# A fused adaLN block with attention and a routed FFN: weight chunks split at another place of the pair step, and FFN rows ahead of splits

## The edit

ScalarE's two chunks go from behind the copy of k (KT) to ahead of the second modulation (H2T). VectorE's go from the end of the step to ahead of the low half of the hidden rows (HL). In the FFN, VectorE does `rows` of slot t-3 ahead of `split` of slot t-1 in each turn, not behind it.

```diff
@@ ScalarE, step @@
                     nc.scalar.activation(AM[:, :, TOK:SEQ], psS.rearrange("p (b c) -> p b c", b=2)[:, :, TOK:SEQ],
                                          ACT.Copy).then_inc(am_side, 1)
+                if weights is not None:
+                    act.wait_ge(ws_ready, 4)
+                    weights_high(weights[1], weights[0])
                 if has(r):
 
                     ge(act, xn2_turned, r + 1)
...
                     last.then_inc(kt_ready, 1)
-                if weights is not None:
-                    act.wait_ge(ws_ready, 4)
-                    weights_high(weights[1], weights[0])
                 if has(p):
                     ge(act, v_done, p + 1)
@@ VectorE, step @@
                                                    op0=ALU.max, op1=ALU.add).then_inc(sig_ready, 1)
+                if weights is not None:
+                    weights_low(2 * weights[1], weights[0])
                 if has(r):
 
                     ge(dve, hi_ready, r + 1)
...
                     last.then_inc(var_ready, 1)
-                if weights is not None:
-                    weights_low(2 * weights[1], weights[0])
@@ VectorE, FFN @@
-            ffn_loop(dve, ((-1, split, False), (-3, rows, True)), mix)
+            ffn_loop(dve, ((-3, rows, True), (-1, split, False)), mix)
```

## What the kernel has to compute

```python
mod = (silu(c) @ wmod).reshape(32, 6, 1, 128)
sa, ca, ga, sb, cb, gb = (mod[:, k] for k in range(6))
ga, gb = ((2 * (g >= 0) - 1) * maximum(abs(g), 0.25) for g in (ga, gb))
h = layernorm(x) * (1 + ca) + sa
# linear attention: sigma = elu + 1 of q and k (32 wide); a causal local part, and a
# part read from a given memory; both are normalised, gated and projected by w_o
x = x + ga * attention(h)
h = layernorm(x) * (1 + cb) + sb
# FFN: 8 experts, 128 -> 512 -> 128, exact gelu, the best 2 per token by softmax gate
x = x + gb * moe_ffn(h)
```

## The kernel as it stood

| | before |
|---|---|
| median of 3 runs | 810.93 us (807.05 to 812.1) |
| the profiled execution | 804.24 us, span 802.3 us |
| busy, PE / DVE / ACT / POOL | 417.3 / 440.9 / 333.3 / 290.7 us |

### One profiled run, no edit

The page is one execution under the profiler, slowest core; times in us unless marked ns, Lnnn a source line. Parts: engine busy times, 40 slices in busy tenths (PEclk is TensorE's granted clock), DMA queues, the critical chain, the costliest instruction groups (busy, mean ns, idle before and its releaser), DMA issues.

```text
span 802.3 us, 14898 instructions
## 1 busy us (share of the span) xinstructions
PE 417.3 (52%) x4184; PEld 348.2 (43%) x4185; DVE 440.9 (55%) x1035; ACT 333.3 (42%) x746; POOL 290.7 (36%) x344
## 2 busy tenths in 40 slices
PE   5444773400076500546299999211599935887000
PEld 4334662400065400435099998000498814675000
DVE  7888888301188501655078888010499914666713
ACT  3444884210187210443066765000366603456621
POOL 3281000777300575028600003777000172431773
PEclk9766886655588655668589999555699966798555
DMA  9940334211235211303134334221133322331622
GB/s 236 308 133 1 104 123 126 77 51 52 85 114 156 60 51 40 106 27 93 59 73 93 98 92 111 66 56 52 43 93 97 94 76 56 88 90 51 186 69 65
DMA packets 129680, 73.19 MB, mean 91 GB/s; under 512 B 53744, under 2 KB 122992, under 8 KB 129392
## 3 DMA queue, kind: packets, MB, share of 16 engines
q1 hardware_dynamic: 121456, 56.02, 25.5%
q0 software_dynamic: 8192, 16.79, 7.2%
HBM read 21.75 MB, written 34.90 MB: 71 GB/s over the span
## 4 chain that ended last, share of the span: by engine, by line
PE 40%; issue 28%; DVE 15%; another core or an unknown queue 5%; ACT 5%; POOL 4%; DVEq 1%; DMA 1%; ACTq 1%; SPq 0%; POOLq 0%
PE psA L1160 17%; PE psA L1148 8%; POOL ROW L493 4%; PE psV L1148 4%; PE psH L1148 4%; DVE ATT L753 2%; PE psH L1057 2%; DVE stats L692 2%; PE psA L1066 1%; DVE w_bound L928 1%; PE psA L1068 1%; DVE X L825 1%; PE psA L1067 1%; ACT ATT L589 1%
## 5 line engine op out<-in xcount | busy, mean ns | idle before, releaser
L493 POOL DMA_INDIRECT ROW<-slot_out,POS x128 | 131.6, 1028 | 259.7 <-DMA slot_out<-VP 166.7
L482 POOL DMA_INDIRECT slot_rows<-ROW,POS x128 | 127.7, 998 | 194.1 <-DVE EXPT L903 156.0
L1160 PE MATMUL psA<-WST,ATT 128*128 x2040 | 155.9, 227 | 68.7 <-issue 66.6
L1160 PEld LDWEIGHTS psA<-WST,ATT 128*128 128x128 f16 x2040 | 132.2, 101 | 90.1 <-issue 82.9
L967 DVE TENSOR_SCALAR ATT<-ATT,f_scales 128x1024 f16<-128x1024 f32 x85 | 63.9, 752 | 166.4 <-remote 133.1
L637 ACT ACTIVATE ATT<-psA,b1T,f_scales 128x256 f32<-128x256 f32 x172 | 83.0, 562 | 141.2 <-issue 63.8
L969 DVE SCALAR_TENSOR_TENSOR ATT<-ATT,f_scales 128x1024 f16<-128x1024 f32 x85 | 109.1, 1284 | 3.0
L1148 PE MATMUL psA<-WT,WST 128*128 128x256 f16 x516 | 72.0, 287 | 12.6 <-issue 7.8
L637 ACT ACTIVATE ATT<-psV,b1T,f_scales 128x256 f32<-128x256 f32 x84 | 42.8, 560 | 75.1 <-PE psH L1148 49.2
L1057 PE MATMUL psH<-ident,ATT 128*128 128x128 f32 x64 | 15.1, 379 | 94.2 <-DVE ATT L753 76.5
L1148 PEld LDWEIGHTS psA<-WT,WST 128*128 x516 | 49.8, 102 | 24.8 <-issue 17.4
(11 more groups left out here) (197 smaller groups left out, 723.7 us busy)
## 6 DMA issues: line engine op xcount, KB each, us to landing
slot_out<-VP SPq DMA_DIRECT2D x85, 128.0 KB
slot_rows<-zero SPq DMA_DIRECT2D x9, 1024.0 KB, 5.4
X<-in_x SPq DMA_DIRECT2D x8, 512.0 KB, 7.0
WST<-in_W SPq DMA_DIRECT2D x2, 2048.0 KB, 14.9
WST<-WT SPq DMA_DIRECT2D x16, 256.0 KB
out<-X SPq DMA_DIRECT2D x16, 256.0 KB
slot_rows<-ROW,POS POOLq DMA_INDIRECT x128
GA<-gate_rows SPq DMA_DIRECT2D x1, 2048.0 KB, 9.6
```

The source lines that it names most:

```text
L482: nc.gpsimd.indirect_dma_start(xg[g], bass.IndirectOffsetOnAxis(ap=POS[:, k * TILES + t:k * TILES + t + 1], axis=0), ROW[:, t * 2 * D:(t + ...
L493: nc.gpsimd.indirect_dma_start(YG[:, o:o + D], None, yg[g], bass.IndirectOffsetOnAxis(ap=POS[:, i:i + 1], axis=0)).then_inc(gathered[c % 2 ...
L1160: last = mm(psD[k % 2][:, h * D:(h + 1) * D], a[:, k % 2, i:i + TOK], W2S[:, ds(e * 2 * FF + b * FF + m * D, D)], start=(m == 0 and c == 0 ...
```

## Expected

The prediction took the dependent ring to bound the looped steps and TensorE the FFN. Eight steps at 0.65 us gave 5 us, two routings about 0.8 us each, 6.5 us in all: 804.5 us, range 797 to 812 us.

## On the chip

Faster: a run takes 1.6% less time than it did.

| | before | after |
|---|---|---|
| median | 811.51 us (4 runs, 807.05 to 813.06) | 797.92 us (4 runs, 797.08 to 799.29) |
| the profiled execution | 804.24 us | 797.57 us, span 795.8 us |
| ratio | | 0.9837, 95% interval 0.9809 to 0.9866 |

The change makes the kernel 13.6 us faster by the medians. The two profiled executions differ by only 6.7 us, because the trace of before is of a quick execution. A second trace of the kernel before was therefore taken; it is of one of 811.89 us, near the median.

What follows compares the result with a forecast made beforehand.

Steps and rivals of the forecast that it cites:

- within 1%: Whole kernel: the outcome that the time changes by no more than 1% either way, chance 0.56.
- a ring of dependent work: Looped steps: ScalarE's second norm, VectorE's XN2, TensorE's transposes, ScalarE's H2T and onward; chunks hold 1.33 and 1.41 us.
- 0.65 us a looped step: Looped steps: estimated gain per step left after VectorE's delays, put at 0.5 to 0.9 us.
- Eight steps: Looped steps: the estimated gain of 0.65 us counted over eight of them, 5 us.
- 0.8 us more ahead of two routing stages: Last looped step ahead of each of two routings: VectorE's tail goes, about 0.8 us more each.
- the routing's term: Ahead of a routing stage: about 0.8 us gained as the last looped step loses VectorE's tail.
- The other end of VectorE's chunks: End of the looped step: VectorE's chunks stand 1.41 us in the ring, ahead of the next mask product.
- the gain shifts everything behind it: Behind the steps: scatters wait for the routing, so the 6.5 us should shift the rest earlier, not vanish.
- in the FFN I expect nothing: FFN: no gain from VectorE's order, TensorE being busy 79.08 of 80 and 39.87 of 40 us.
- The feared rival: Stretch with mixing: VectorE stalls 0.3 us in each of 40 slots, gain eaten, 817 us; no separate chance.

## Review

### Why the prediction was right in direction and too small

The forecast was 804.5 us from 810.93, a gain of 6.5 us; measured was 797.92 us against 811.51, a gain of 13.6 us. The range of 797 to 812 us held it, near its lower edge, and "within 1%", held likeliest, was not what came.

**The main cause.** In the looped steps of the attention part two weight chunks were being split in a ring of dependent work, 1.33 us on ScalarE and 1.41 us on VectorE, while both engines idled 0.8 to 1.3 us elsewhere in the same step. Moved into these waits they cost little: two steps ahead of the first scatter fell from 10.0 and 10.6 us to 9.2 and 9.3 us. Both chunk moves alone, with the FFN as it was, brought the kernel to 801.84 us against 810.98, ratio 0.9878 (0.981 to 0.9946): 9.1 of the 13.6 us. The new order of VectorE's work in the FFN, alone, brought 3.9 us.

**The step that was mis-sized: 0.65 us a looped step.** In the two steps named it was 1.0 us (10.3 to 9.3 us on average, by five traces with both chunks where they were and two with both moved). Part of it is the clock: where TensorE's transposes ahead of ScalarE's second modulation (H2T) ran at a granted clock of 1.00 in both kernels, a step fell by 0.7 to 0.9 us (9.96 to 9.21, 10.15 to 9.30), near the forecast; where they ran at 0.50 before, ScalarE's wait was longer, the chunk filled it as well, and the step fell by 1.2 to 1.3 us. The forecast took ScalarE's gain, 0.8 to 1.3 us, and cut it by what VectorE's chunks would put off: the low half HL, the update of x and the statistics. The statistics did come later in the step, by 0.5 us, but they had time: before they ended at 105.28 us while the norm that reads them began at 106.74 us, 1.46 us later, when ScalarE got to it. After they ended at 105.85 us and the norm began at 106.09 us, still behind them. A delay was charged to a branch with 1.5 us to spare. ScalarE then has no listed gap left in the step; it is busy 9.03 and 9.12 us of the 9.2 and 9.3 us, and its own work sets them.

**"Eight steps" and "0.8 us more ahead of two routing stages" were not what the trace has.** Ahead of the first scatter lie four of the steps and one routing. There the forecast adds up to 3.4 us, and the first scatter came 3.7 us earlier on average (139.2 to 140.4 us in five traces with both chunks where they were, 136.5 and 136.0 us with both moved). The last of these steps fell from 11.0 to 10.2 us with the routing's term in it, so larger steps and a smaller term cancelled: luck, in part. The fifth step's chunks ran beside the first scatters. The second routing has no chunk directly ahead of it: one more step without any lies between, 9.6 us long in the first trace of before and in that of after, so its 0.8 us were not there to be had.

**The other end of VectorE's chunks was seen, but its weight was not.** They stood ahead of the mask product and the refinement of the norm. In the kernel before this path and ScalarE's end together, at 107.23 and 107.26 us. With ScalarE's chunks moved alone the kernel stayed where it was, 810.41 us against 810.98 (ratio 0.9988, interval 0.9953 to 1.0022): the refinement waited for VectorE until 107.80 us, 1.0 us after ScalarE was done. In that step ScalarE also waited 0.20 us for the DMA that writes the chunks back and 0.82 us for other transposes, so the 1.0 us is not the only cause. ScalarE's move paid only with VectorE's; VectorE's alone was not run.

**That the gain shifts everything behind it held.** With both chunk pairs moved alone, the second scatter began 8.2 and 10.4 us earlier than in the two traces of before, and the last gathers 4.8 and 12.6 us earlier; in the whole change the second scatter began 4.9 and 7.1 us earlier. Where single traces lie so far apart, what the stretch of the first scatters adds to the steps stays open. The scatter waits for the routing, the routing for the steps. The spread between two traces of the same kernel (3.2 us in one stage) is as large as what a single stage gains; this is why the first pair of traces showed 6.7 us where the medians show 13.6 us.

**The step that failed: "in the FFN I expect nothing".** The order alone brought 3.9 us, 807.11 against 810.98 us, ratio 0.9941 (0.991 to 0.9971). The argument, TensorE being busy 79 of 80 us, was true of the stretch it was read from, and there the slots do come at the same pace in both kernels (24 of them in 66.4 us). It was carried over to a stretch where TensorE is not busy: during GpSimd's bursts of gathers TensorE did 101 matmuls in 31.2 us. With `rows` ahead of `split` the burst of the second gather begins 32 matmuls earlier in TensorE's work, and 142, 127 and 85 matmuls get done beside the three bursts, not 101, 71 and 64. With all gathers, and VectorE's mixing of what they bring, held back behind the FFN the two orders took 827.35 us (splits ahead) and 828.74 us (rows ahead): the gain hangs on the gathers or the mixing beside the FFN. Between the bursts a matmul takes 0.09 to 0.13 us with either order, which points to the gathers. That it comes from the earlier start within TensorE's work is what the counts suggest; it was not varied by itself.

**The feared rival**, VectorE stalling on `rows` in the stretch with mixing, did not come: 14 slots there (48 to 61) took 36.9 us before and 36.3 us after.

**What stays open** is why the engines nearly stop beside the bursts. By the Trainium skill, page "Runtime: NRT & Kernel Launch", section "Instruction fetch mechanics", the engines fetch their instructions in blocks by DMA, and a taken branch to a block that is not held makes the engine wait for one. TensorE's matmuls come singly here with "issue" ahead of them, time in which the profile shows nothing that it waits for, which would fit. But the trace of before lists the instruction queues too:

```profile
q8 instruction: 14, 0.23, 0.1%
q14 instruction: 18, 0.15, 0.1%
```

These are 32 packets in the whole execution, and none of them lies between 445 and 668 us. TensorE did 149 matmuls in the 72.1 us of gathers from 491.7 us and 101 in the 31.2 us from 637.1 us. As far as these two queues are all, that speaks against fetches as the cause.

### What to carry to other kernels

Work that is not urgent should be put where its engine waits within the same step, and on every engine of the ring at once: where two paths ended within 0.03 us of each other, moving ScalarE's work alone brought nothing that could be measured. A delay that the move causes costs only what exceeds the slack of the branch it falls on; read when the result is used, not only when it is made. A stretch's limiting engine says nothing of the neighbouring stretch; look for the bursts of another engine, and ask which order lets more work be done beside them.

### What the runs showed of the hardware

While GpSimd issues indirect DMAs one after the other (0.94 to 1.7 us each) the other engines almost stop: TensorE did 101 matmuls in 31 us of gathers, where full pace is some 390, and 17.4 of its 17.6 idle us stand ahead of instructions that by the profile waited for nothing. The DMA engines were not full meanwhile, 0.29 busy. So gathers beside the FFN hide less than it seems: with the gathers held back, the FFN was through at 625 us, some 116 us earlier than in the trace of before, and the kernel as a whole only 23 us slower (827.35 against 804.79 us).
